# Near sums kept by features and turned back when finished, and one gate product a step

**Profile.** One profiled execution on the slowest core, in us unless ns is written; L12 is line 12 of the kernel. 1 busy time (PEld: TensorE's weight loads), 2 busy tenths in 40 slices (PEclk: granted clock), 3 DMA queues, 4 the chain that ended last, 5 costly groups with the idle time before them and its releaser, 6 DMA issues. The chain is left out here.

```text
span 699.2 us, 7976 instructions
## 1 busy us (share of the span) xinstructions
PE 398.6 (57%) x1902; PEld 280.1 (40%) x1902; DVE 460.5 (66%) x1555; ACT 426.7 (61%) x1089; POOL 461.7 (66%) x473
## 2 busy tenths in 40 slices
PE   1776796436738438394463968184844657497100
PEld 0454564324516326163351745162522535275100
DVE  4896996995795846758377779768575764546300
ACT  0373998488857826587365968577772769456200
POOL 7666665566667656676675766776755777677772
PEclk9998998776878959788596888597885968789655
DMA  6989688998885956859568689878585755731310
GB/s 162 364 254 340 235 302 286 318 309 264 328 287 155 327 166 224 290 164 323 160 239 292 204 262 299 287 234 302 167 305 174 238 181 163 198 96 47 102 47 19
DMA packets 79874, 159.30 MB, mean 228 GB/s; under 512 B 13970, under 2 KB 48086, under 8 KB 79826
## 3 DMA queue, kind: packets, MB, share of 16 engines
q1 hardware_dynamic: 65106, 129.47, 54.8%
q0 software_dynamic: 14720, 29.32, 14.9%
HBM read 99.75 MB, written 59.95 MB: 228 GB/s over the span
## 5 line engine op out<-in xcount | busy, mean ns | idle before, releaser
L777 ACT ACTIVATE nodes<-nodes,sc 128x128 f32<-128x128 f32 (+1 forms) x462 | 184.0, 485 | 0.0
L758 ACT ACTIVATE turned<-turn_ps 128x512 f32<-128x512 f32 x147 | 80.9, 590 | 165.0 <-PE turn_ps L878 93.2
L669 POOL DMA_INDIRECT rows_dst<-x,dst_list x132 | 129.3, 979 | 77.6 <-DMA rows_src<-x,src_list 39.1
L679 POOL DMA_INDIRECT out<-stash,row_idx x132 | 138.0, 1046 | 63.5 <-issue 35.7
L658 POOL DMA_INDIRECT rows_src<-x,src_list x132 | 129.9, 984 | 61.4 <-issue 37.8
L904 PE MATMUL hid_ps<-turned,w 128*128 128x512 f32 x294 | 162.9, 697 | 3.5 <-ACT turned L758 3.2
L1187 DVE BATCH_NORM_STATS2 stats<-nodes 128x6 f32<-128x256 f32 (+1 forms) x358 | 133.2, 416 | 15.3 <-DMA nodes<-x 15.3
L878 PE MATMUL turn_ps<-ident,rows_src 128*128 128x128 f32 x196 | 35.6, 312 | 113.0 <-DMA rows_src<-x,src_list 106.5
L914 PE MATMUL msg_ps<-w2x,hid 128*128 128x129 f32 x392 | 69.5, 335 | 38.2 <-ACT hid L763 38.2
L904 PEld LDWEIGHTS hid_ps<-turned,w 128*128 128x128 f32 x294 | 63.1, 231 | 69.7 <-issue 62.4
L1383 DVE TENSOR_TENSOR logit<-msg_ps,lin 128x4 f32<-128x4 f32 x49 | 7.7, 157 | 111.3 <-PE msg_ps L914 111.0
(11 more groups left out here) (139 smaller groups left out, 470.2 us busy)
## 6 DMA issues: line engine op xcount, KB each, us to landing
nodes<-x SPq DMA_DIRECT2D x62, 704.0 KB, 6.7
out<-nodes SPq DMA_DIRECT2D x62, 704.0 KB, 4.0
attr_in<-edge_attr SPq DMA_DIRECT2D x49, 256.0 KB, 5.6
near_dst<-line SPq DMA_DIRECT2D x16, 256.0 KB, 6.6
near_x<-x SPq DMA_DIRECT2D x20, 192.0 KB
near_x<-x SPq DMA_DIRECT2D x24, 128.0 KB
out<-near SPq DMA_DIRECT2D x4, 704.0 KB, 6.5
rows_src<-x,src_list POOLq DMA_INDIRECT x132, 5.6
```

The source lines that it names most:

```text
L669: pool.indirect_dma_start(out=rows_dst[:, i % RING, j, :], out_offset=None, in_=x[:, :], in_offset=bass.IndirectOffsetOnAxis(ap=column(dst ...
L679: pool.indirect_dma_start(out=out[:, :], out_offset=bass.IndirectOffsetOnAxis(ap=column(row_idx, i, j), axis=0), in_=stash[:, list_slot(i) ...
L758: act.activation(turned[:, k % 2, c], turn_ps[:, c], ACT.Copy).then_inc(turned_ready, 1)
L777: return act.activation(row, row, ACT.Identity, scale=sc[0:parts, b % 2, 0, col:col + 1], bias=sc[0:parts, b % 2, 1, col:col + 1])
```

**Starting point.**

| what | value |
|---|---|
| median of 3 runs | 696.07 us (690.64 to 696.92) |
| the profiled execution | 700.94 us, span 699.2 us |
| TensorE, matmul | 398.6 us busy (57%) |
| VectorE | 460.5 us (66%) |
| ScalarE | 426.7 us (61%); of it the gate's products 62.6 us, 196 operations |
| GpSimd | 461.7 us (66%) |
| 35 to 150 us: VectorE, DMA share | 97.07 us busy of 115, 0.87 at 289 GB/s |
| 150 to 600 us: DMA share | 0.70 to 0.76 |
| 600 to 700 us: VectorE, DMA share | 29.97 us busy of 100, 0.25 |
| last store of near rows issued | 657.7 us |

**Reference program.**

```python
src_x, tgt = x[src], x[dst]
h = relu(concat([src_x, tgt, edge_attr], -1) @ W1 + b1)
msg = h @ W2 + b2
weight = sigmoid(concat([msg, edge_weight], -1) @ Wa + ba)
out = x + segment_sum(msg * weight, dst, num_segments=100000)
result = layernorm(out, axis=-1)
```

**Change tried.** Near sums are kept with features on the partitions and nodes along the free axis, so a tile's window begins at its first node and one matmul covers it (gated messages stationary, place moving); the windows follow KG, which is narrower than KA. The store of near sums starts at zero instead of at x. Once all sums of a group of blocks are in, TensorE turns the blocks back four at a time and VectorE adds them onto node rows of x. These rows are loaded one group at a time, along the run, into the same store behind the blocks that have been turned. The step at which some groups go out is moved. The bias is added straight into `gated`, and VectorE multiplies the four messages of a step by their weights in one operation in place; ScalarE keeps only the sigmoid. A few of the small table operations at the start fall away.

```diff
-KA = (1, 2, 2, 2, 2, 3, 3, 3, 3, 3, 4, 4, 4, 4, 4, 4)
-LOW = 48
...
-NEAR_OUT = {4: (77, 91), 5: (70, 77), 13: (59, 70), 14: (48, 59), 15: (37, 48), 19: (26, 37),
-            20: (14, 26), 23: (4, 14), 25: (0, 4)}
+NEAR_OUT = {5: (77, 91), 7: (70, 77), 13: (59, 70), 15: (48, 59), 17: (37, 48), 19: (26, 37),
+            21: (14, 26), 23: (4, 14), 25: (0, 4)}
...
+def row_pieces(b):
+
+    low, high = NEAR_OUT[b]
+    pieces = [(b, first, min(first + 4, high)) for first in range(low, high, 4)]
+    if b == BATCHES - 1:
+        return {K: pieces}
+    soon = 2 if ADDED_BEFORE[b] <= 10 else 0
+    return {2 * b - 1: pieces[:soon], 2 * b: pieces[soon:]}
+
+
+def row_pieces_at(k):
+
+    return [p for b in NEAR_BATCHES for p in row_pieces(b).get(k, ())]
+
+
+ADDED_BEFORE = {b: sum(top > low for top in FINAL.values()) for b, (low, _) in NEAR_OUT.items()}
...
-NEAR_IN = {0: (76, 91), 1: (62, 76), 2: (48, 62), 6: (32, 48), 8: (16, 32), 10: (0, 16)}
-NEAR_PIECES = 3
-ADDED_BEFORE = {4: 2, 5: 2, 13: 6, 14: 6, 15: 6, 19: 10, 20: 10, 23: 13, 25: 16}
+NEAR_IN = {0: 5, 11: 7, 15: 13, 27: 15, 31: 17, 35: 19, 39: 21, 43: 23, 44: 25}
...
-                low, high = NEAR_IN[k]
-                sp.dma_start(near[:, low:high, :], blocks_of(x, low, high)).then_inc(near_landed[low < LOW], 16)
+                low, high = NEAR_OUT[NEAR_IN[k]]
+                wait(sp, rows_added, taken_before(low + BEHIND, high + BEHIND))
+                sp.dma_start(rows_of(low, high), blocks_of(x, low, high)).then_inc(near_landed, 16)
...
-            def gates(k):
+            def gate(k):
                 act.wait_ge(logit_ready, k + 1)
                 act.activation(weight[:, k % 2], logit[:, k % 2], ACT.Sigmoid).then_inc(weight_ready, 1)
-                act.wait_ge(raw_ready, k + 1)
-
-
-                act.wait_ge(weight_ready, k + 1)
-                for j in range(G):
-                    act.activation(gated[:, k % 2, j, :], raw[:, k % 2, j, :], ACT.Copy,
-                                   scale=weight[:, k % 2, j:j + 1]).then_inc(gated_ready, 1)
...
-                    pe.wait_ge(gated_ready, G * k + j + 1)
-                    for w in range(width):
-                        b = first + j * width + w
-                        last = pe.matmul(sum_ps[:, use % 2, w * P:(w + 1) * P], place[:, b * P:(b + 1) * P],
-                                         gated[:, k % 2, j, :], start=True, stop=True)
-                    last.then_inc(sum_ready, 1)
+                    if j == 0:
+                        pe.wait_ge(gated_ready, k + 1)
+                    b = first + j * width
+                    pe.matmul(sum_ps[:, use % 2, 0:width * P], gated[:, k % 2, j, :], place[:, b * P:(b + width) * P],
+                              start=True, stop=True).then_inc(sum_ready, 1)
+
+            def turn_sums(b, low, high):
+
+                use = USE[("rows", b, low, high)]
+                bank_free(use)
+                pe.wait_ge(near_added, G * ADDED_BEFORE[b])
+                pe.wait_ge(v_added, 1)
+                for i in range(low, high):
+                    last = pe.transpose(sum_ps[:, use % 2, (i - low) * P:(i - low + 1) * P], near[:, i * P:(i + 1) * P],
+                                        ident[:])
+                last.then_inc(sum_ready, 1)
...
+            step(dve.memset(near[:, 0:NB // 2 * F], 0.0))
...
-                if n == 0:
-                    dve.wait_ge(near_landed[0], 16 * NEAR_PIECES)
-                if n == 2:
-                    dve.wait_ge(near_landed[1], 16 * NEAR_PIECES)
+                n, width = near_number(g), KG[g]
+                bases = loaded(dve.engine, base_row[0:1, g * G:(g + 1) * G], (NB - width) * P)
                 for j in range(G):
                     use = USE[(D_, n, j)]
                     dve.wait_ge(sum_ready, use + 1)
                     wait(dve, near_added, G * n + j)
-                    window = near[:, bass.ds(blocks[j], width), :]
-                    dve.tensor_tensor(window, window, sum_ps[:, use % 2, 0:width * P].rearrange("p (w f) -> p w f", f=F),
-                                      ALU.add).then_inc(near_added, 1)
+                    window = near[:, bass.ds(bases[j], width * P)]
+                    dve.tensor_tensor(window, window, sum_ps[:, use % 2, 0:width * P], ALU.add).then_inc(near_added, 1)
...
+                dve.tensor_tensor(gated[:, k % 2].rearrange("p (a b) f -> p a b f", a=2), msgs[:, :, :, 0:F],
+                                  b2_all[:, 0:F].unsqueeze(1).unsqueeze(1).to_broadcast([P, 2, 2, F]), ALU.add)
                 dve.tensor_tensor(logit[:, k % 2].rearrange("p (a b f) -> p a b f", a=2, b=2), msgs[:, :, :, F:F + 1],
                                   lin[:, first:first + G].rearrange("p (a b f) -> p a b f", a=2, b=2), ALU.add
                                   ).then_inc(logit_ready, 1)
-                dve.tensor_tensor(raw[:, k % 2].rearrange("p (a b) f -> p a b f", a=2), msgs[:, :, :, 0:F],
-                                  b2_all[:, 0:F].unsqueeze(1).unsqueeze(1).to_broadcast([P, 2, 2, F]), ALU.add).then_inc(raw_ready, 1)
+
+            def weigh(k):
+
+
+                dve.wait_ge(weight_ready, k + 1)
+                dve.tensor_tensor(gated[:, k % 2], gated[:, k % 2], weight[:, k % 2].unsqueeze(2).to_broadcast([P, G, F]),
+                                  ALU.mult).then_inc(gated_ready, 1)
...
+            def add_rows(b, low, high):
+
+                use = USE[("rows", b, low, high)]
+                dve.wait_ge(near_landed, 16 * (NEAR_BATCHES.index(b) + 1))
+                dve.wait_ge(sum_ready, use + 1)
+                rows_ = rows_of(low, high)
+                dve.tensor_tensor(rows_, rows_, sum_ps[:, use % 2, 0:(high - low) * P].rearrange("p (b f) -> p b f", f=F),
+                                  ALU.add).then_inc(rows_added, 1)
...
+            step(dve.memset(near[:, NB // 2 * F:NB * F], 0.0))
...
+                    weigh(k - 1)
                     sum_list(k - 1, rows_now[spare:])
                     list_stats(STEPS[k - 1][1], b)
                 elif is_near(k - 1):
                     do(rows_now[:spare])
+                    weigh(k - 1)
                     sum_near(k - 1, rows_now[spare:])
                 else:
                     do(rows_now)
                 if k == V_STEP:
                     add_v()
+                for piece in row_pieces_at(k):
+                    add_rows(*piece)
```

More of the change, by code:

```diff
@@ L95, in is_near, with half_of, before_in_buffer @@
     return 0 <= k < K and STEPS[k][0] == D_
[L98 to L105, removed]
+def half_of(n):
+    return 8 * (n % 2) if KG[DG - 1 - n] <= 2 else 0
+def before_in_buffer(n):
+    alone = n == 0 or KG[DG - 1 - n] > 2 or KG[DG - n] > 2
     return n if alone else n - 1
+def row_pieces(b):
[8 more added lines that the diff above has]
+ADDED_BEFORE = {b: sum(top > low for top in FINAL.values()) for b, (low, _) in NEAR_OUT.items()}
 def sum_uses():
@@ L121, in sum_uses @@
                 uses.append(("head", l))
+        uses += [("rows", *p) for p in row_pieces_at(k)]
     return {u: i for i, u in enumerate(uses)}
@@ L126, with taken_before @@
 USES = list(USE)
-EXTRAS = [u for u in USES if u[0] != D_]
+EXTRAS = [u for u in USES if u[0] not in (D_, "rows")]
+PIECES = [u[1:] for u in USES if u[0] == "rows"]
+def taken_before(first, last):
+    return max((i + 1 for i, (_, low, high) in enumerate(PIECES) if low < last and high > first), default=0)
 def list_groups_of(b):
@@ L228, in build @@
         in_block = sb("in_block", [P, DT])
-        v_match = sb("v_match", [1, P])
-        base_row = sb("base_row", [1, DT], I32)
-        block_row = sb("block_row", [1, DT + 1], I32)
+        base_row = sb("base_row", [1, DT + 1], I32)
         unsorted = sb("unsorted", [1, 1], I32)
@@ L251, in build @@
         stash = sb("stash", [P, STASH_G * G, F])
-        near = sb("near", [P, NB, F])
+        near = sb("near", [P, (NB + BEHIND) * F])
         nodes = sb("nodes", [P, SLOTS, ROWS, F])
@@ L256, in build, with rows_of @@
         sc = sb("sc", [P, 2, 2, WIDEST])
+        def rows_of(low, high):
+            return near[:, (low + BEHIND) * F:(high + BEHIND) * F].rearrange("p (b f) -> p b f", f=F)
         early = stash[:].rearrange("p t f -> p (t f)")
@@ L281, in build @@
         finals_f = at(3840, 152)
-        limit = at(4080, 4 * (DT + 1)).rearrange("p (k t) -> p k t", k=4)
-        calc = at(4352, 6 * (DT + 1)).rearrange("p (k t) -> p k t", k=6)
-        whole = at(4864, DT + 1, I32)
+        limit = at(4080, 2 * (DT + 1)).rearrange("p (k t) -> p k t", k=2)
+        calc = at(4352, 2 * (DT + 1)).rearrange("p (k t) -> p k t", k=2)
         spread = at(4992, P + 1)
@@ L365, in build @@
         near_x_landed = sems("near_x_landed", 2)
-        near_landed = sems("near_landed", 2)
+        near_landed = sem("near_landed")
         x_landed = sems("x_landed", SLOTS)
@@ L397, in build @@
         v_added = sem("v_added")
+        rows_added = sem("rows_added")
```

(89 more changed lines are left out.)

13 lines of the change are left out of this document (3 added, 10 removed).

**Estimate beforehand.** The prediction took GpSimd's indirect transfers and its waits for landings to bound the kernel. From 696 us, 8 us saved in pauses, 2 given back and 2 lost to slower issue gave 692 us, range 680 to 708 us.

**Outcome.** Run time went up by 1.9%.

The kernel after takes 707.46 us (median of 10 runs, 705.25 to 710.02), the kernel before 696.02 us (median of 10 runs, 688.70 to 703.83). The ratio is 1.0191, with a 95% interval of 1.0154 to 1.0227: 1.9% slower.

A forecast was written before the change was run, and what follows sets the result against it.

The forecast's parts named there:

- GpSimd paces, and the compute engines have room: Whole run: GpSimd's 460 indirect transfers set the time; compute engines finish near 658 us of 699.2.
- VectorE gains about 46 us: VectorE, off the path: products 33 us, turned-back additions 15, second clearing 5, narrower windows 7 off; net about +46 us.
- TensorE broke even: TensorE, off the path: 192 products become 64 wider ones and 91 turns at 0.3 us come in, about even.
- 2 us lost to transfers that are issued more slowly while VectorE works more: GpSimd's issue of transfers, on the path: slower while VectorE works more, 2 us lost.
- 8 us saved from the pauses of the first 200 us, 2 given back: GpSimd's landing pauses: 5.0 MB of node rows leave the first 150 us, saving 8 us, 2 given back later.
- The rival, VectorE full and GpSimd waiting for TensorE: Between 35 and 150 us VectorE fills up, the ring of four gathers runs full, GpSimd waits for TensorE: about 706 us.

**Why the prediction was wrong.**

The main cause of the slowdown is the form in which the gate's product was moved to VectorE, not the amount of work it adds there. Multiplying the four messages of a step by their weights is one 128x512 `tensor_tensor` of 684 ns, and both of its inputs lie in on-chip memory outside PSUM. While it runs, GpSimd's issue of an indirect transfer is held: beside it a transfer took 1.129 us in the mean, beside the equally long bias addition, which reads PSUM (TensorE's output memory), 0.959 us. GpSimd issues the 460 transfers that pace the kernel end to end, so holding goes into the time, less what shorter pauses for landings take back. With the gate's products alone given back to ScalarE, and all the rest of the change kept, the kernel took 696.67 us instead of 707.46, its ratio to the kernel before was 0.9996 (0.9964 to 1.0027), and GpSimd was busy for 455.2 us instead of 466.8.

The Trainium skill says this of the two engines ("SBUF — State Buffer", sections "SBUF: two separate sides" and "Who interferes with whom"): a VectorE instruction with two inputs in SBUF contends with a GpSimd instruction that reads SBUF, because its second input comes through the read interface that they share, and whichever starts first holds it for its whole instruction. By that rule, with the issue of an indirect transfer as GpSimd's instruction (it takes its row numbers from a tile on the chip), the trace agrees: a transfer that started 0.09 us into a product took 1.42 us, where 0.94 is usual, additions with one input in PSUM left transfers at 0.95 to 0.96 us, and beside one-hot comparisons of two such tiles, up to 2.3 us long, the mean was 1.332 us. The second of these sections also says of an older probe that `tensor_tensor` did not stall GpSimd's DMAs; here it held the indirect ones, and the measurement decides. That the shared interface is what holds them is the page's account; the runs show only the holding.

Point by point:

- **GpSimd paces, and the compute engines have room: right.** In eight traces the span is 589.3 to 590.2 us, plus the time that transfers take beyond 0.945 us each ("held"), plus the waits for landings. After the change TensorE still released GpSimd for only 1.2 us in all.
- **VectorE gains about 46 us: right in size.** It went from 460.5 to 502.4 us busy, 42 us more. TensorE broke even, as forecast (398.6 and 398.8 us).
- **"2 us lost to transfers that are issued more slowly while VectorE works more": this is the term that failed.** It had the right place and the wrong size, and tied the loss to how much VectorE works where it hangs on which operation it runs. The loss is 11.0 us by the held time of the traces with the gate on ScalarE (18.5 us) and on VectorE (29.5), 11.7 us by GpSimd's busy time. Beside the product itself 8.8 us were held. Beside the additions of list rows, which also read two tiles outside PSUM, it was 7.5 us instead of 3.4, and elsewhere 1.2 us less. Such additions were in the kernel before too, where 24.6 us were held in all, so one trace of each does not give the loss to the microsecond. With four scalings by one weight a partition in place of the product, VectorE worked 11 us more for the gate (44.5 instead of 33.5 us), and the ratio to the kernel before fell from 1.0191 to 1.0056, with 23.3 us held.
- **8 us saved from the pauses of the first 200 us, 2 given back: not borne out.** The pauses ahead of destination gathers there fell from 23.7 to 16.7 us, so that part seemed to agree. But the kernel before with its gate moved, and with its loads where they were, ran its 100th transfer as far ahead of the trace before (6.3 us) as the kernel after did (5.3 us). In the kernel after with its rows read early, it was only 0.5 us ahead, so a gain at the front may be real; no run shows it in the total. The kernel before with its rows read late, and its store cleared at the start, took 698.59 us beside 696.41 us (ratio 1.0035, 0.9999 to 1.0071), and the kernel after with its rows read early took 706.74 us instead of 707.46. Where this traffic lies in time was worth nothing that shows here. One trace of the kernel before was too little to call pauses of single transfers a price.
- **The rival, VectorE full and GpSimd waiting for TensorE, gave 706 us, and its mechanism is refuted.** The wait never came (1.2 us), and the kernel with more VectorE work, 514.3 us busy with four scalings against 502.4, was the faster one. That its 706 us is close to the measured 707.46 is chance.

A last test took the messages out of it. To the kernel with its gate on ScalarE one more product a step was added, by ones, into a table that stays as it is, for nobody. It took 710.51 us beside 698.74 us of the kernel before, and its ratio, 1.0090 (1.0044 to 1.0136), lies clear of the 0.9996 (0.9964 to 1.0027) without it; held time rose from 18.5 to 31.5 us. So the product slows the kernel whoever needs its result. By the medians (ratio 1.0169) that is the whole cost; by the ratio it is about half, and the rest could be that the gate now waits in VectorE's order.

What stays open: the parts do not add up. Moved to VectorE in the kernel before, the gate cost 3.5 us (ratio 1.0057, 1.0020 to 1.0095); on top of the turned near sums it cost 10.8 us by the medians; and the near sums alone cost nothing. In the traces the five kernels with turned-back sums have landing waits of 88.3 to 94.6 us, and the three with the old sums 80.1 to 86.8 us, so that part of what the product costs may be taken up by shorter pauses there. Between the traces with the gate on ScalarE and on VectorE held time rose by 11.0 us and landing waits fell by 3.7. No run separated this. Four scalings, too, left 0.56% that isn't accounted for. And the scalings differ from the product in two ways, one tile as input instead of two, and 301 ns each instead of 684: a running sum of two tiles, 340 ns long, left transfers at 0.977 us, as the scalings did (0.978). Length alone isn't it, as the bias addition is as long as the product, but four short products of two tiles were not run.

**To carry to other kernels.**

When GpSimd issues the transfers that pace a kernel, look at what VectorE runs beside it by form and not by busy time: before a product moves there, count its inputs outside PSUM and mind its length. One `tensor_tensor` of two such tiles cost more than four scalings that took VectorE a third longer. If the span equals the pacing engine's transfers plus its waits, as here to within 1 us, read every change of the time in those two terms, and take more than one trace before a few us of single waits enter a sum.

**What was not expected of the hardware.**

- A transfer's issue by GpSimd (0.94 to 0.95 us undisturbed) was longer by 0.48 us for each us that a VectorE `tensor_tensor` with both tiles in on-chip memory outside PSUM ran beside it, by 0.06 us for scalings of node rows, and by nothing for one that read PSUM, at the same 0.68 us of VectorE's time. The 0.48 is a mean: taken form by form over the eight traces, it was 0.33 for the gate's product (684 ns) and 0.29 for the additions of list rows (674 ns), 0.77 for one-hot comparisons of 1.7 us, and 0.10 for the running sums of 340 ns, which read two such tiles too. In the kernel before, a transfer issued at 28.06 us, beside a `pick` that ran from 27.00 to 29.27 us, took 2.03 us.
- Four scalings of 128x128 in a row took 44.5 us in 49 steps, 0.91 us a step, where the mean of one alone is 301 ns: they overlap by a quarter.
